# Attention and mixture of experts on one core: feature transposes behind the fourth visit, results evicted between the exponentials of the sixth

**Profile.** The page is one execution under the profiler, slowest core; times in us unless marked ns, Lnnn a source line. Parts: engine busy times, 40 slices in busy tenths (PEclk is TensorE's granted clock), DMA queues, the critical chain, the costliest instruction groups (busy, mean ns, idle before and its releaser), DMA issues.

```text
span 486.6 us, 13500 instructions
## 1 busy us (share of the span) xinstructions
PE 475.0 (98%) x4523; PEld 325.1 (67%) x4524; DVE 374.0 (77%) x688; ACT 353.5 (73%) x769; POOL 334.1 (69%) x424
## 2 busy tenths in 40 slices
PE   8999999999999999999999999999999999999996
PEld 3455555454545545455444499999999999977773
DVE  7989779999999998999993376666666666266886
ACT  2578888788878888888888676666666666476673
POOL 6677745533689888898888538777787876675532
PEclk9999999999999999999999999999999999999999
DMA  6547433310303655432211122222222225174653
GB/s 192 177 138 225 184 146 127 113 67 27 128 21 116 214 175 169 133 123 95 68 36 62 52 81 65 75 77 70 79 73 65 81 65 152 39 211 142 179 151 102
DMA packets 55900, 54.68 MB, mean 112 GB/s; under 512 B 8432, under 2 KB 42576, under 8 KB 55600
## 3 DMA queue, kind: packets, MB, share of 16 engines
q1 hardware_dynamic: 50736, 44.12, 29.5%
q0 software_dynamic: 4544, 9.35, 5.8%
q10 hardware_dynamic: 576, 0.62, 0.4%
HBM read 20.77 MB, written 18.68 MB: 81 GB/s over the span
## 4 chain that ended last, share of the span: by engine, by line
PE 76%; POOL 9%; ACT 4%; DVE 4%; issue 3%; DMA 2%; SPq 1%; POOLq 0%; DVEq 0%; ACTq 0%
PE av_bank L1000 12%; PE st_banks L973 11%; PE av_bank L1203 11%; POOL sorted_x L711 4%; PE mx_pair L1188 4%; PE mx_pair L1190 4%; PE mx_pair L1189 4%; ACT probs L1411 3%; DVE neg_max L1751 2%; PE st_banks L1188 2%; PE st_banks L1189 2%; PE st_banks L1190 2%; PE st_banks L1171 2%; PE av_bank L1015 2%; PE st_banks L870 2%
## 5 line engine op out<-in xcount | busy, mean ns | idle before, releaser
L1751 DVE TENSOR_REDUCE neg_max<-mx_pair 128x2 fp32r<-128x256 f32 (+3 forms) x256 | 200.8, 817 | 21.1 <-PE mx_pair L957 16.4
L1411 ACT ACTIVATE probs<-st_banks 128x512 f32<-128x512 f32 (+1 forms) x384 | 178.2, 531 | 39.4 <-PE st_banks L973 37.2
L973 PE MATMUL st_banks<-q_st,k_st 32*128 32x384 f32 (+3 forms) x512 | 112.3, 392 | 3.7 <-DMA q_st<-m_sq 0.8
L973 PEld LDWEIGHTS st_banks<-q_st,k_st 32*128 32x128 f32 x512 | 57.7, 182 | 76.9 <-ACT probs L1411 56.0
L814 POOL DMA_INDIRECT y_tok<-y_sb,y_rows x78 | 77.5, 994 | 45.0 <-issue 30.6
L1000 PE MATMUL av_bank<-probs,v_wide 128*18 128x128 f32 (+2 forms) x1272 | 93.7, 385 | 0.0
L947 PE MATMUL mx_pair<-k_st,q_st 31*128 31x256 f32 (+3 forms) x512 | 88.7, 383 | 0.6 <-DVE neg_max L1751 0.5
L711 POOL DMA_INDIRECT sorted_x<-xn_rows,slot_idx x64 | 62.9, 983 | 13.5 <-issue 12.9
L1203 PE MATMUL av_bank<-edn,hidT 128*128 (+1 forms) x468 | 58.6, 275 | 0.0
L1203 PEld LDWEIGHTS av_bank<-edn,hidT 128*128 128x128 f32 (+1 forms) x468 | 55.3, 191 | 0.3 <-issue 0.2
L670 POOL TENSOR_SCALAR_AFFINE_SELECT probs<-probs 128x1024 f32<-128x1024 f32 x32 | 35.2, 1101 | 28.4 <-ACT probs L1411 28.1
(11 more groups left out here) (230 smaller groups left out, 893.6 us busy)
## 6 DMA issues: line engine op xcount, KB each, us to landing
sorted_x<-zeros SPq DMA_DIRECT2D x13, 387.0 KB, 3.3
xg<-sorted_x SPq DMA_DIRECT2D x39, 129.0 KB, 2.3
q_st<-q_hi SPq DMA_DIRECT2D x14, 256.0 KB
k_st<-k_hi SPq DMA_DIRECT2D x14, 256.0 KB
picked<-y_tok SPq DMA_DIRECT2D x14, 256.0 KB, 4.0
egu<-in_e_gu SPq DMA_DIRECT2D x2, 1408.0 KB, 7.1
x_all<-in_x SPq DMA_DIRECT2D x8, 256.0 KB, 3.8
q_st<-m_sq SPq DMA_DIRECT2D x128, 2.0 KB
```

What stands on the lines that cost most here:

```text
L973: ins = pe.matmul(st_banks[:, i % 3, lo:lo + w], k_st[buf][32 * j:32 * j + 32, g, kb * P:(kb + 1) * P], q_st[buf][32 * j:32 * j + 32, g, k ...
L1411: act.activation(dst, src, ACT.Exp, scale=SCALE).then_inc(st_free, 1)
L1751: ins = dve.tensor_reduce(neg_max[:, g, 0, h:h + 2, qb], mx_pair[i % 2][:, :, lo:lo + (qb + 1) * P], AX.X, ALU.max, negate=True)
```

**Timings so far.**

| what | value |
| --- | --- |
| time, median of 3 runs | 487.75 us |
| the profiled execution's own time, its span | 488.3 us, 486.6 us |
| PE, DVE, ACT, POOL busy, share of the span | 98%, 77%, 73%, 69% |
| chain that ended last: PE, POOL, ACT, DVE | 76%, 9%, 4%, 4% |
| probabilities, L1411, ACT, 384 of them | 178.2 us |
| maxima, L1751, DVE, 256 of them | 200.8 us |
| feature transposes, L925, 28 of them | 0.27 us each |
| feature evictions, L1397, 7 of them | 0.60 us each |
| result evictions, L1417, 16 of them | 0.61 us each |

**Computes.**

```python
def reference(x, W1, b1, Wp, bp, gate_w, expert_gate, expert_up, expert_down,
              shared_gate, shared_up, shared_down):        # x: 8 x 512 x 128
    xn = _layernorm(x)
    return x + _L0_attn_ref(xn, W1, b1, Wp, bp) + _L0_ffn_ref(xn, gate_w, ...)

# attention: 16 heads of 8 features, causal
    q, k, v = (h[..., :d], h[..., d:2 * d], h[..., 2 * d:])
    w = jnp.einsum('bhqd,bhkd->bhqk', q, k) / dk
    w = jax.nn.softmax(w * mask - (1.0 - mask) * NEG_BIG, axis=-1)
    a = jnp.einsum('bhqk,bhkd->bhqd', w, v)
    a = jnp.swapaxes(a, 1, 2).reshape(B, S, E)
    return a @ Wp + bp

# experts: top 2 of 8, and one shared expert, 352 hidden features
    comb = jnp.zeros((T, E), xf.dtype).at[jnp.arange(T)[:, None], topi].add(topw)
    ...
    return (shared + routed).reshape(B, S, H)
```

**Patch.** The feature transposes and their eviction move from the end of their step to behind the fourth visit, and `first_misc` and `second_misc`, which give the order of the bank fills, follow. In even steps the eviction of results moves from ahead of the exponentials of units 10 and 11 (those of the sixth visit) to between the two.

```diff
@@ first_misc
-    return []
+    return [("feat", (s - 5) // 4)] if s % 4 == 1 and 5 <= s <= 29 else []
@@ second_misc
-    if s % 4 == 1 and 5 <= s <= 29:
-        return [("feat", (s - 5) // 4)] + ([("tot",)] if s == 9 else [])
+    if s == 9:
+        return [("tot",)]
@@ TensorE
                 if valued_in(s):
                     project_values(valued_in(s))
+                if s % 4 == 1 and 5 <= s <= 29:
+                    features((s - 5) // 4)
                 if scored:
                     scores(s, (8,))
@@
                 if s == 4:
                     logits_by_token(1)
-                if s % 4 == 1 and 5 <= s <= 29:
-                    features((s - 5) // 4)
                 if s == 9:
                     tile_totals()
@@ ScalarE
                 if valued_in(s):
                     values_out(valued_in(s))
+                if s % 4 == 1 and 5 <= s <= 29:
+                    features_out((s - 5) // 4)
                 exponents(s, (8, 9))
+                exponents(s, (10,))
                 if s >= 1 and s % GP == 0:
                     results_out_of(s - 1)
                 if s == 11:
                     ...
-                exponents(s, (10, 11))
+                exponents(s, (11,))
@@
                 if s == 4:
                     logits_out(1)
-                if s % 4 == 1 and 5 <= s <= 29:
-                    features_out((s - 5) // 4)
                 if s == 9:
                     totals_out()
```

**Predicted.** TensorE was taken to bound most of attention (76% of the chain of waits), with GpSimd holding the chain from 235 us. Gains of 1.0 + 0.5 less 0.3 us made 1.2 us, so 486.5 us, range 485.1 to 488.0 us.

**Outcome.** Run time went up by 1.7%.

The changed kernel took 498.38 us (median of 4 runs, 492.49 to 500.73) against 487.73 us before (487.66 to 487.93); the ratio is 1.017, with a 95% interval of 1.0139 to 1.0201. It is slower, where 486.5 us was forecast. Measured once more it took 491.63 us (median of 12 runs, 487.93 to 502.15) against 488.59 us before (29 runs, 487.6 to 491.5), a ratio of 1.0041 (1.0010 to 1.0072). The kernel before stayed within 4.2 us in all of its later executions (55 on two chips, 487.35 to 491.50 us); the changed one scatters over 14 us.

The account below looks back on a forecast made before the run.

Parts of the forecast that it names:

- from 235 us on the chain is GpSimd's: Masks and scatters without slack until the expert stage; gains of steps 25 to 31 are lost, only an earlier start counts.
- the sum: Over the whole kernel: 1.0 us from results plus 0.5 from transposes, minus 0.3 VectorE may take back: 1.2 us gained.
- The rival that was named: Steps 5 to 21: fifth-visit maxima 0.5 us later, handed on by VectorE; value products wait; about 489 us; slower 0.12.
- the results moved behind the tenth unit's exponential: End of steps 6, 14, 18, 22, and 12: eviction no longer delays the next scores; 0.2 us each, 1.0 us.
- other even steps: Outside the five counted steps the eviction is late too, but just ends before the value products; no gain counted.
- For the transposes: Middle of feature steps: moved behind the fourth visit they fill part of a 0.61 us stall; 0.1 us each, 0.5 us.
- Two readings: An attention step where the change acts takes 7.2 to 8 us; VectorE is 99% busy in the routing steps.

**Why the prediction was wrong.**

The main cause of the outcome is one of the seven moves of feature transposes, that of step 29. With only these transposes and their eviction moved, the kernel took 493.4 us (median of 12) against 488.6 us before, and six of the twelve executions stood above 494 us against none of 29; with everything changed but them, it took 488.35 us, with none of twelve above 494 us. The changed kernel itself took 498.4 us in its first four runs and 491.6 us in twelve more. What it loses is TensorE's clock: executions above 494 us had mean granted clocks of 0.985 or less, and the kernel before never less than 0.992 in 55.

**What they did there.** Ahead of step 30 TensorE waits for VectorE's maxima of the last group, in the source an explicit wait (`if s == GROUPS - 2`). VectorE needs 1.03 us for its last two reductions once TensorE has made their input. The transposes at the end of step 29 lay in just this time, 0.6 us of work that covered half of it. Moved forward, they left TensorE idle for 1.11 us instead of 0.54 us, and in the profile of the changed kernel TensorE then ran at half clock from 267.5 to 274.4 us. In the four profiles of kernels with all seven pairs moved, the 1.1 us wait had lower clock behind it every time; with the pair of step 29 moved alone the profiled execution kept 1.00, so that the loss behind the wait is frequent, not certain. That the longer wait is what lets the clock fall is argued from these profiles; the changed kernel with unused matmuls in this wait, which would test it, was not measured. The Trainium skill ("TensorE: Matmul & The Clock Gate", section "A second HAM failure mode: psum-queue depth-cycling") tells of a kernel whose many short idle times between groups of matmuls made the clock swing between its two levels. The profile of the changed kernel agrees in part: the clock fell three times although no idle time behind the start was longer than 1.1 us, but there the last fall stands behind a single wait and not behind many.

**The step that failed** is the prediction's claim that from 235 us on the chain is GpSimd's, so that what steps 25 to 31 gain is lost there and nothing in them counts. As plain time this nearly held: with the longer wait and the clock at 1.00 the span was 486.9 us against 486.6 us. But the claim was used to skip the last moved pair. That pair was the only one with a wait for VectorE directly behind it, and neither that wait nor TensorE's clock had a term in the sum or a rival of its own. The rival that was named, VectorE handing on later maxima in steps 5 to 21, gave 489 us by another mechanism: measured at VectorE's transpose of the row maxima, a mark that stands once in each step, the changed kernel lost less than 0.1 us between steps 3 and 25 (6.16 us behind the kernel before at the start, 6.23 us at the end).

**The terms of the sum** were small in fact. For the results moved behind the tenth unit's exponential, 0.2 us on each of five steps was forecast. In step 22 the time from the last value products to the first ones of the next step fell from 2.09 us (205.85 to 207.94 us) to 1.99 us (212.26 to 214.25 us), 0.10 us. The prediction also said that in other even steps the eviction ends just before the value products need it. It became the last wait there too: in step 24, where values are projected, the same time went from 2.07 us (220.79 to 222.86 us) to 2.00 us (227.09 to 229.09 us), and in step 26, with nothing projected, from 2.04 us to 2.00 us, with 0.60 us of that eviction in the chain; no loss, but next to no gain. With the results alone moved the kernel took 489.0 us against 488.1 us; its profile had the same span as before, and by these marks it lost 0.3 us from step 3 to step 25, so that the forecast gain of 1.0 us isn't there. For the transposes 0.5 us was forecast in steps 5 to 21; with them alone moved, the kernel made up 0.2 us from step 3 to step 25. Both terms together came to nothing: with the transposes of step 29 and their eviction kept in place, the ratio is 1.0004, interval 0.9981 to 1.0027. Two readings were off as well: by the marks, steps 5 to 24 of the kernel before took 6.7 to 8.9 us each, not 7.2 to 8 us, and over the five steps from 110 to 149 us VectorE was busy for at most 98% of a step, not 99%. The forecast hardly hangs on them.

**What stays open.** The largest single loss in the profile after, 6.2 us, lies at half clock from 28.6 to 45.6 us, ahead of every changed instruction. A wait at 260 us can't be its cause. Executions above 494 us came in 20 of 45 runs of the four kernels with the transposes of step 29 moved that ran beside others (and in three of four of the first measurement), in none of the 55 runs of the kernel before beside them, and in one of 24 runs of the two kernels without that move. So they come with that move, but by what way it brings a loss at 28 us isn't shown, and so it isn't shown either that the late wait is all that the move does to the clock. Just before 28.6 us TensorE waits for a DMA in most of the kernels. Its length there doesn't tell the cases apart: 0.48 and 0.74 us with the clock falling behind it, 0.60, 0.52 and 0.46 us without. Unused matmuls put ahead of this wait in the changed kernel shortened it only to 0.38 us and left the median at 492.7 us, beside 493.0 us with the transposes alone moved. The second stretch, from 243.6 to 247.0 us, came with the results in either place, and has no cause shown. Nor have the smaller losses of the kernel before, which stood above 490 us in 8 of 55 executions.

**What to carry to other kernels.**

Before work is moved away from ahead of a wait of TensorE, look at what it covers, even where GpSimd holds the chain of waits: here 0.6 us of transposes had kept a wait at 0.54 us, and behind the bare wait of 1.1 us the clock was low in four of five profiles. Move repeated work occurrence by occurrence: six of seven moves left the median where it was, and the kernels that held the last, next to the end of a pipeline, had medians 3 to 11 us higher. And when a kernel that repeated within 0.3 us in four runs suddenly scatters over 8 us, read the granted clock by stretches before any order of instructions.

**What the runs showed that was not expected.**

- The clock fell behind a wait of 1.1 us, at the end of a stretch at clock 1.00 in which TensorE was busy for 18.84 of 20.5 us. The three half-clock stretches of one execution lasted 17.0, 3.4 and 6.9 us, with TensorE shown busy throughout each: being busy didn't bring the clock back at once.
- The same 20 matmuls that open every kernel took 7.24 us in the profiles of the kernel before and of the results moved alone and 7.25 us with the pair of step 29 kept, but 5.83, 5.84, 5.88, 6.57 and 5.82 us in the five profiles with that pair moved, although nothing in TensorE's order differs up to there. Both profiles with the half-clock stretch from 28.6 us on are among those five. The Trainium skill ("TensorE: Matmul & The Clock Gate", section "What's actually happening") says that the window over which the clock gate watches TensorE runs freely and doesn't start with the kernel, so that the start-up varies from run to run. Varying it does; that it parts the kernels so neatly in eight profiles, one for each, may be chance and wasn't tested.
